# Two transformer layers with cross attention on one core: GpSimd's clears and band copies cut into pieces, some clears given to ScalarE, and a new static order

## The chip, the cores and the metric

The kernel runs on one core of one Trainium2 chip. A core has five engines with an instruction queue each: TensorE (PE in the profile, its weight loads PEld), VectorE (DVE), ScalarE (ACT), GpSimd (POOL) and SyncE (SP), which here only starts transfers between the chip's main memory and on-chip memory (SBUF). Matmul results land in eight banks of PSUM. An engine carries out its own queue in order, and engines wait for one another by semaphores. The metric is the device time of one execution in microseconds, lower is better; for the kernel before it is 586.23 us, the median of three runs.

## The reference, cut to what matters

Two layers follow each other on `x` of shape (4, 256, 160): four batches of 256 tokens, width 160. A layer is self attention, cross attention to a context of 64 tokens per batch, and a gated feed-forward part, each behind a layer norm and each added to `x`. There are 20 heads of 8 columns. Layer 0 is plain:

```python
h1 = _ln(x, n1_g, n1_b)
x = _attn(h1, h1, q1, k1, v1, o1_w, o1_b, heads) + x
h2 = _ln(x, n2_g, n2_b)
x = _attn(h2, context, q2, k2, v2, o2_w, o2_b, heads) + x
h3 = _ln(x, n3_g, n3_b)
a, g = jnp.split(h3 @ ff_w1 + ff_b1, 2, axis=-1)
x = a * jax.nn.gelu(g, approximate=False) @ ff_w2 + ff_b2 + x
```

Layer 1 has the same three parts, but rounds q, k and v to 8 bits with one scale for a whole tensor (`delta = max|x| / 127`), rounds the softmax weights to 8 bits with one scale as well, and uses the tanh form of gelu:

```python
q, k, v = fq_sym(x @ Wq), fq_sym(ctx @ Wk), fq_sym(ctx @ Wv)
w = fq_zero(softmax(scores * dh ** -0.5))
out = einsum('bhnm,bhmd->bhnd', w, v) @ Wo + bo
```

A scale over a whole tensor makes all four batches meet at one point before the attention of layer 1 can begin.

## The kernel before

All work is cut into tasks, each a stage and a key: attention `a` (0 and 1 are self and cross attention of layer 0, 2 and 3 those of layer 1) and batch `b`, with units of heads below that. The function `whole_plan()` builds one list of 816 tasks with a greedy rule. For each task that is ready it sums expected waiting on the engines (weights in `WAITING`), the length of the way that is left (`PER_WAY`) and two hand-set tables, `ADVANTAGE` and `SKEW`, and takes the cheapest. All engines then walk the same list and each issues its share of every task, so that the tables set the order on all five queues, and the rotation of the PSUM banks too.

The start of the kernel runs as follows for each batch. VectorE takes mean and variance (`variance`, L1383 and L1384), GpSimd makes the reciprocal deviation (`rstd`, L732 and L733), VectorE normalizes (`xn`, L1404), TensorE transposes (`norm`, L949), ScalarE scales into `hA` and `hB` (L1255, L1257), and TensorE projects to k or q (`projk`, `projq`, L961 and L962). A projection is split into three bf16 parts: ScalarE casts the first (L1266), VectorE makes the other two (L1423 to L1426). SyncE sends the parts to main memory (`sendk` L871, `sendq` L867) and fetches them back head by head into `KH` and `Q` (`fetchk` L907, `fetchq` L893), since heads have to lie in other partitions. A fetch of a batch waits until its send has landed. SyncE's queue holds, for batch 0 and then 1: sendk, fetchk, sendq, fetchq. Then come the scores (TensorE L1056, and a max over them by VectorE, L1541), the row maxima (`maxrow`, L1552 to L1556 and the transfer L916), the exponentials (TensorE L1097, ScalarE L1308) and their product with v (`pv`, L1143).

Rows 64 to 127 of `Q` and `KH` hold constants that must be in place before a fetch writes its own rows: `KH` and `KX` get ones from GpSimd, `Q` zeros. Batch 0 of `Q` and the whole of `V0` (a view of `v_rg`) are cleared by VectorE behind its first `xn` (L1412 to L1414); batches 1 to 3 of `Q` by GpSimd (L757). GpSimd also sends four bias rows (L749), clears `VX0` (L750) and other tiles, and later, between the `rstd` tasks of layer 0's end, clears tiles of layer 1: `VX1` and `kxpad` (L795, L796), `kpad` and `qpad` (L805, L802), `KB` (L809) and `V1` (L813). In layer 1's cross attention it copies the transposed k into bands of `KB` (L786), which the scores (TensorE L1060) wait for. Each clear of GpSimd is one instruction over up to 2560 elements of a partition:

```python
g.memset(Q[64:128, b, :, :].bitcast(F32), 0.0)      # L757, three of them
g.memset(KB[:, :, :].bitcast(F32), 0.0)             # L809
g.memset(V1[:, :, :, :].bitcast(F32), 0.0)          # L813
```

In layer 1 VectorE rounds q and k with one scale (`round`, L1471 and L1472), TensorE turns them, and ScalarE and VectorE copy the turned halves (L1275, L1499).

Of the kernel before, what the change touches and what calls it, by code (L numbers as in the profile page):

```python
# [50 lines left out]
WAITING = {"PE": 1.776, "ACT": 0.2575, "DVE": 0.3193, "POOL": 0.0885, "SP": 0.1277}  # L51
PER_WAY = 0.0439
ADVANTAGE = {("band", 3): 1.6, ("columns", 0): 1.7, ("context", 0): 13.3, ("ctxk", 1): -1.4, ("ctxk", 3): -0.2,
             ("ctxv", 1): 1.0, ("ctxv", 3): -7.4, ("down", 0): 1.8, ("down", 1): 0.4, ("even2", 2): -0.1,
             ("exp", 2): 3.0, ("exp2", 2): -0.8, ("fetchk", 0): 12.1, ("fetchk", 1): -0.5, ("fetchq", 0): 7.6,
             ("fetchq", 1): 1.2, ("gate", 0): -0.8, ("gate", 1): -1.0, ("gelu", 0): 1.4, ("gelu", 1): -1.6,
             ("load", 1): 8.2, ("load", 2): 5.8, ("load", 3): -0.2, ("load", 4): 8.0, ("lrow", 2): -0.5,
             ("lrow", 3): 0.2, ("maxrow", 0): -0.2, ("maxrow", 1): 2.1, ("maxturn", 2): 0.2, ("maxturn", 3): 1.9,
             ("norm", 1): 0.5, ("norm", 2): -0.8, ("norm", 3): 0.2, ("norm", 4): -2.8, ("norm", 5): -0.8,
             ("out1", 0): 0.6, ("out1", 1): 0.3, ("out1", 2): 1.7, ("out1", 3): 0.3, ("out2", 1): -0.2,  # L60
             ("out2", 2): -1.6, ("out2", 3): -0.1, ("out3", 0): 0.6, ("out3", 1): 0.3, ("out3", 2): -0.8,
             ("out3", 3): -1.2, ("parts", 2): 5.5, ("parts2", 3): -6.3, ("peak", 2): 2.1, ("peak", 3): -4.2,
             ("projk", 0): 1.3, ("projk", 2): 0.1, ("projq", 1): 0.4, ("projq", 2): -1.8, ("projq", 3): -6.4,
             ("projv", 0): -0.5, ("pv", 1): -0.3, ("pv", 3): 0.2, ("quant", 2): 0.5, ("quant", 3): -20.9,
             ("quantv", 2): 9.1, ("quantv", 3): 6.5, ("round", 3): 5.4, ("rows", 2): 0.4, ("rows", 3): -3.9,
             ("rstd", 0): -0.4, ("rstd", 1): 4.5, ("rstd", 2): -0.3, ("rstd", 3): 4.4, ("rstd", 4): -2.2,
             ("rstd", 5): -1.2, ("score", 2): 0.4, ("score", 3): 2.5, ("sendk", 0): 1.7, ("sendk", 1): 5.2,
             ("sendq", 0): -0.2, ("sendq", 1): -0.8, ("turn", 2): 1.8, ("wmax", 2): 0.8, ("wmax", 3): -0.8,
             ("xn", 0): -0.9, ("xn", 3): -0.1, ("xn", 4): 13.2, ("xn", 5): -0.8, ("zmin", 2): 3.0}
SKEW = {("ctxk", 3): -0.3, ("down", 0): -0.2, ("down", 1): 1.3, ("even2", 2): 0.1, ("fetchk", 1): -0.2,  # L70
        ("fetchq", 1): -0.3, ("gelu", 1): -0.5, ("lrow", 2): 0.4, ("maxrow", 1): 0.2, ("maxturn", 3): -0.1,
        ("norm", 0): -0.4, ("norm", 1): -0.1, ("norm", 2): -0.1, ("out1", 2): 1.9, ("out2", 1): 0.2, ("out3", 0): 0.1,
        ("out3", 1): 0.1, ("out3", 2): 0.1, ("out3", 3): -0.1, ("parts2", 2): -0.9, ("parts2", 3): -2.0,
        ("round", 2): -0.5, ("rows", 2): 0.4, ("rstd", 1): -0.5, ("rstd", 3): 1.1, ("rstd", 4): -0.7, ("rstd", 5): 0.2,
        ("score", 2): 0.1, ("sendk", 0): -1.9, ("turn", 3): 0.2, ("xn", 0): -2.2, ("xn", 2): -0.1, ("xn", 3): -0.4,
        ("xn", 5): -1.9}
# [423 lines left out]
def two_layers(nc, t, out):  # L500
# [29 lines left out]
    with ExitStack() as ctx:  # L530
# [184 lines left out]
        def _(pool):  # L715
# [955 lines left out]
```

## Time and profile before

| what | value |
|---|---|
| runs | 586.17, 586.23 and 589.85 us, median 586.23 us |
| the profiled execution | 589.04 us, its span on the core 587.3 us |
| mean granted TensorE clock | 0.843 of full speed |
| busy PE | 469.2 us (80%) |
| busy DVE | 344.4 us (59%) |
| busy ACT | 300.5 us (51%) |
| busy POOL | 66.6 us (11%) |
| transfers | 19.22 MB, mean 33 GB/s |

A share is an average over stages of unlike kind, so one reads the span in stretches: up to about 42 us the first k and q are made and fetched; to 72 us stand the first two batches' scores; to about 180 us layer 0's attention, then its cross attention and feed-forward part to 270 us; from there layer 1, with its meeting point at 270 to 290 us and that of its cross attention at 455 to 472 us. A line of the timeline has its start, its length, engine, line of the code, tiles, and in brackets how long the engine had been idle before it and for what.

### The profile page before, as it was taken

How to read it: one execution, taken by the hardware profiler on the slowest of the kernel's cores; microseconds unless marked ns; L12 is line 12 of the kernel's file. 1: busy time of each engine (PE TensorE's matmuls, PEld its weight loads, DVE VectorE, ACT ScalarE, POOL GpSimd, SP SyncE). 2: the span in 40 equal slices, each digit the busy share in tenths (PEclk: the TensorE clock that was granted, in tenths of full speed). 3: DMA queues.
4: the chain of work that ended last, by engine and by line, in shares of the span. 5: the costliest groups of instructions: out<-in, count | busy, mean ns of one | idle time of the engine just before them, and what ended most of it. 6: DMA issues, size and time to landing. Idle time of an engine off the chain costs nothing.

```text
span 587.3 us, 10383 instructions
## 1 busy us (share of the span) xinstructions
PE 469.2 (80%) x3929; PEld 324.0 (55%) x3929; DVE 344.4 (59%) x697; ACT 300.5 (51%) x513; POOL 66.6 (11%) x108
## 2 busy tenths in 40 slices
PE   3657767879899898898655988868999479689998
PEld 1434444656568697787412333334447466458887
DVE  6689915777537362355999553066674793565422
ACT  3310183527584626632403777779994238695221
POOL 5481000000001042022000000000011300001000
PEclk9976898989999998999955686755557689799999
DMA  3367642334230200003000000000000000000000
GB/s 97 63 125 178 158 92 30 59 77 71 55 72 1 69 4 1 1 1 84 2 1 1 1 1 1 2 1 1 2 1 1 1 3 1 1 2 1 13 11 23
DMA packets 17036, 19.22 MB, mean 33 GB/s; under 512 B 2156, under 2 KB 14796, under 8 KB 16988
## 3 DMA queue, kind: packets, MB, share of 16 engines
q1 hardware_dynamic: 16860, 18.56, 14.2%
q8 instruction: 33, 0.54, 0.4%
q14 instruction: 15, 0.12, 0.1%
q0 software_dynamic: 128, 0.00, 0.0%
HBM read 14.45 MB, written 3.85 MB: 31 GB/s over the span
## 4 chain that ended last, share of the span: by engine, by line
PE 55%; DVE 23%; ACT 10%; issue 7%; DMA 2%; POOL 2%; SPq 0%; ACTq 0%; DVEq 0%; POOLq 0%
PE bank L1143 7%; ACT E L1308 7%; DVE k_rg L1541 7%; PE bank L1199 6%; PE bank L1200 6%; PE bank L1211 5%; DVE mx L1541 3%; PE bank L1088 3%; PE bank L1168 3%; PE bank L1056 3%; PE bank L1136 3%; PE bank L1097 3%; PE bank L1188 2%; PE bank L1105 2%; PE bank L1189 2%
## 5 line engine op out<-in xcount | busy, mean ns | idle before, releaser
L1308 ACT ACTIVATE E<-bank,qs 128x1024 f32<-128x1024 f32 (+1 forms) x120 | 109.6, 986 | 18.9 <-PE bank L1088 14.4
L1541 DVE TENSOR_REDUCE mx<-bank 128x4 f32<-128x1024 f32 (+1 forms) x60 | 59.0, 1036 | 17.7 <-PE bank L1056 17.7
L1541 DVE TENSOR_REDUCE k_rg<-bank 128x4 f32<-128x1024 f32 (+1 forms) x60 | 58.9, 1043 | 15.3 <-PE bank L1042 14.6
L732 POOL TENSOR_SCALAR ve<-mv 128x2 f32<-128x2 f32 x24 | 5.9, 248 | 464.1 <-DVE mv L1384 464.0
L1308 ACT ACTIVATE E<-bank 128x1024 f32<-128x1024 f32 (+1 forms) x60 | 48.9, 883 | 11.9 <-PE bank L1097 7.4
L1563 DVE TENSOR_SCALAR kx_rg<-E 128x1024 bf16<-128x1024 f32 (+1 forms) x60 | 35.5, 604 | 24.1 <-ACT E L1308 19.4
L1199 PE MATMUL bank<-hA,F1A 128*128 128x256 f32 x160 | 48.2, 382 | 0.2 <-ACT hB L1257 0.2
L1200 PE MATMUL bank<-hB,F1B 96*128 96x256 f32 x160 | 47.7, 378 | 0.0
L1275 ACT COPY Q<-bank 128x768 bf16<-128x768 bf16 x28 | 22.0, 808 | 45.5 <-PE bank L1017 45.5
L1017 PE MATMUL bank<-identb,Q 128*128 128x128 bf16 x280 | 25.8, 254 | 20.5 <-DVE Q L1494 8.5
L1088 PE MATMUL bank<-Q 11*128 11x256 bf16 x320 | 33.9, 372 | 10.1 <-ACT E L1308 5.2
L1326 ACT COPY outT<-bank 128x256 f32<-128x256 f32 x80 | 28.2, 386 | 22.8 <-PE bank L1143 19.6
L1056 PE MATMUL bank<-k_rg,Q 125*128 125x256 bf16 x160 | 27.0, 312 | 15.5 <-DVE mx L1541 8.1
L1266 ACT CAST k_rg<-bank 80x512 bf16<-80x512 f32 x13 | 7.5, 579 | 57.1 <-PE bank L962 38.1
L1017 PEld LDWEIGHTS bank<-identb,Q 128*128 128x128 bf16 x280 | 20.8, 115 | 27.1 <-issue 22.3
L1211 PE MATMUL bank<-F,k_rg 128*128 128x160 f32 x160 | 28.3, 342 | 6.4 <-DVE k_rg L1651 6.4
L1404 DVE TENSOR_SCALAR xn<-x,mv,rs 128x160 f32<-128x160 f32 x48 | 23.2, 525 | 17.1 <-POOL rs L733 17.0
L1200 PEld LDWEIGHTS bank<-hB,F1B 96*128 96x128 f32 x160 | 30.3, 189 | 4.4
L1143 PE MATMUL bank<-E,selS 128*32 128x256 f32 x320 | 30.7, 519 | 1.8 <-ACT E L1308 1.8
L1211 PEld LDWEIGHTS bank<-F,k_rg 128*128 128x128 f32 x160 | 27.0, 223 | 7.5 <-issue 7.1
L1199 PEld LDWEIGHTS bank<-hA,F1A 128*128 128x128 f32 x160 | 28.7, 189 | 4.5 <-issue 1.0
L1622 DVE TENSOR_TENSOR x<-x,bank 128x320 f32<-128x320 f32 x24 | 11.7, 486 | 33.2 <-PE bank L1211 19.1
(200 smaller groups left out, 885.9 us busy)
## 6 DMA issues: line engine op xcount, KB each, us to landing
Q<-q_parts SPq DMA_DIRECT2D x24, 240.0 KB
q_parts<-k_rg SPq DMA_DIRECT2D x8, 240.0 KB, 3.7
k_rg<-k_parts SPq DMA_DIRECT2D x8, 160.0 KB
k_parts<-k_rg SPq DMA_DIRECT2D x5, 240.0 KB, 2.6
k_rg<-k_parts SPq DMA_DIRECT2D x4, 240.0 KB
k_rg<-k_parts SPq DMA_DIRECT2D x8, 80.0 KB
F1A<-in_L_xattn_ff_w SPq DMA_DIRECT2D x1, 640.0 KB, 6.2
F1A<-in_L_xattn_Wff SPq DMA_DIRECT2D x1, 640.0 KB, 4.3
```

The source lines that it names most:

```text
L1017: last = turn(o[:, g, 128 * i:128 * i + 128], src.rearrange("p h c -> p (h c)"), identb[:, :])
L1056: last = mm(o, Q[0:r, b, h, s], kt, start=True, stop=True)
L1088: last = mm(ps[k][:, N * j:N * j + N], KT[r, b, g, 128 * j:128 * j + 128], QT[r, b, g, :], start=True, stop=True)
L1143: last = mm(p[32 * k:32 * k + 32, 0:N], lhs, src[:, ring[k], N * j:N * j + N], start=first and j == 0, stop=final and j == 1)
L1199: mm(p[:, o:o + N], F1A[:, 128 * c:128 * c + 128], hA[:, tok], start=True, stop=False)
L1200: last = mm(p[:, o:o + N], F1B[:, 128 * c:128 * c + 128], hB[:, tok], start=False, stop=True)
L1211: last = mm(p[:, D * k:D * k + D], src[:, j, 128 * k:128 * k + 128], F2[:, j, :], start=j == 0, stop=j == FC - 1)
L1308: A(E[:, i % RING:i % RING + n, :], src, ACT.Exp, scale=SCALE if a < 2 else qs[:, a - 2, 8:9]).then_inc(*done)
L1326: copy(outT[a % 2][:, g, :], bank_of(stage, key)[:, 0:N]).then_inc(*release(stage, key))
L1404: last = V.tensor_scalar(xn[:, tile, :], x[:, tile, :], mv[:, tile, 0:1], rs[:, tile:tile + 1], ALU.subtract, ALU.mult)
L1541: V.tensor_reduce(dst, src, X, ALU.max, negate=True).then_inc(*release(stage, key))
L1563: V.tensor_scalar(EB[:, r % RING:r % RING + n, :], E[:, i % RING:i % RING + n, :], MAGIC, -MAGIC, ALU.add, ALU.add).then_inc(rounded, 1)
```

## The change

GpSimd's clears are written as several instructions over 320 (or 512) elements each: `F1B`, `VX1`, `kxpad`, `kpad`, `qpad`, `KB` and `V1`. Its four band copies over 1280 elements become twenty over 256. The clears of `Q` are made by ScalarE, batch 0 ahead of all its work and batches 1 to 3 behind its casts of projk (0, 0), projq (0, 0) and projk (0, 1); that of `V0` by ScalarE behind norm (0, 0). They read a one-column tile `zero`, repeated. GpSimd's second `rstd` moves behind the clears of `KX` and `VX0`. The four bias rows are sent by SyncE at the head of task `load 1`. The tables of numbers of the planner are new throughout.

```diff
-WAITING = {"PE": 1.776, "ACT": 0.2575, "DVE": 0.3193, "POOL": 0.0885, "SP": 0.1277}
+WAITING = {"PE": 1.5482, "ACT": 0.2575, "DVE": 0.3193, "POOL": 0.0871, "SP": 0.1327}
...
             pool.wait_ge(made_k, 3)
-            rstd(*rstds[1])
-            pool.wait_ge(made_w, 2)
-
-            for i, nm in ((3, "L0_xattn_o1_b"), (5, "L0_xattn_o2_b"), (9, "L1_xattn_bo1"), (11, "L1_xattn_bo2")):
-                pool.dma_start(WB[32:33, i, :], t[nm].rearrange("(a d) -> a d", a=1)).then_inc(b_in, 16)
             link(g.memset(VX0[:, :, :, :], 0.0))
...
-            for k in rstds[2:B]:
+            for k in rstds[1:B]:
                 rstd(*k)
-            for b in range(1, B):
-                g.memset(Q[64:128, b, :, :].bitcast(F32), 0.0).then_inc(made_q, 1)
-                pool.wait_ge(made_q, b)
...
-                        g.tensor_copy(KB[q].rearrange("p (g i) t -> p g i t", i=4)[:, :, r, :], KXT[q]
-                                      ).then_inc(band_in, 1)
-                        pool.wait_ge(band_in, r + 1)
+                        for k in range(G):
+                            g.tensor_copy(KB[q, 4 * k + r, :], KXT[q, k, :]).then_inc(band_in, 1)
+                            pool.wait_ge(band_in, G * r + k + 1)
...
-                    link(g.memset(KB[:, :, :].bitcast(F32), 0.0))
+                    for k in range(G):
+                        link(g.memset(KB[:, 4 * k:4 * k + 4, :].bitcast(F32), 0.0))
...
-                    g.memset(V1[:, :, :, :].bitcast(F32), 0.0).then_inc(made1, 1)
+                    for k in range(NT - 1):
+                        link(g.memset(V1[:, k, :, :].bitcast(F32), 0.0))
+                    g.memset(V1[:, NT - 1, :, :].bitcast(F32), 0.0).then_inc(made1, 1)
...
+                    if key == 1:
+                        sp.wait_ge(made_w, 2)
+                        for i, nm in ((3, "L0_xattn_o1_b"), (5, "L0_xattn_o2_b"), (9, "L1_xattn_bo1"),
+                                      (11, "L1_xattn_bo2")):
+                            sp.dma_start(WB[32:33, i, :], t[nm].rearrange("(a d) -> a d", a=1)).then_inc(b_in, 16)
...
+            def clear(b):
+
+                A(Q[64:128, b, :, :].bitcast(F32), zero[64:128, 0:1].unsqueeze(2).to_broadcast([64, H, N // 2]), ACT.Copy
+                  ).then_inc(made_q, 1)
+
+            act.wait_ge(zero_in, 1)
+            clear(0)
...
+                    if key == (0, 0):
+                        copy(V0[:, :, :, :].rearrange("p t h c -> p (t h) c"),
+                             zero[:, 0:1].unsqueeze(2).to_broadcast([128, 4 * H, 32])).then_inc(made_v, 1)
...
+                    if (stage, key) in (("projk", (0, 0)), ("projq", (0, 0)), ("projk", (0, 1))):
+                        clear(2 * b + 1 + (stage == "projq"))
...
-                        link(V.memset(V0[:, :, :, :], 0.0))
-                        V.memset(V0[:, :, :, DH:DH + 1], 1.0).then_inc(made_v, 1)
-                        V.memset(Q[64:128, 0, :, :].bitcast(F32), 0.0).then_inc(made_q0, 1)
```

On VectorE, at the start, behind the memsets that follow its first `xn`, there stood (k_rg is the place of the split parts; the first three k_rg rows belong to projk (0, 0)):

```order
L1412 MEMSET v_rg 128x2560
L1413 MEMSET v_rg 128x80
L1414 MEMSET Q 64x2560
L1383 BN_STATS st<-x 128x6
L1384 BN_AGGR mv<-st 128x2
L1383 BN_STATS st<-x 128x6
L1384 BN_AGGR mv<-st 128x2
L1404 TENSOR_SCALAR xn<-x,mv,rs 128x160 x2
L1423 TENSOR_TENSOR k_rg<-bank,k_rg 80x512
L1425 CAST k_rg<-k_rg 80x2x256
L1426 TENSOR_TENSOR k_rg<-k_rg 80x2x256
```

and there stands now:

```order
L1408 BN_STATS st<-x 128x6
L1409 BN_AGGR mv<-st 128x2
L1408 BN_STATS st<-x 128x6
L1409 BN_AGGR mv<-st 128x2
L1445 TENSOR_TENSOR k_rg<-bank,k_rg 80x512
L1447 CAST k_rg<-k_rg 80x2x256
L1448 TENSOR_TENSOR k_rg<-k_rg 80x2x256
L1429 TENSOR_SCALAR xn<-x,mv,rs 128x160 x2
```

The three memsets are gone, and the split of the first k stands ahead of `xn` of batch 1.

On ScalarE, behind its four copies of the first weights, the rows up to the transposed context (ctxT) and the next norm were these, where the two casts are those of projk (0, 0) and projq (0, 0):

```order
L1255 ACTIVATE hA<-bank,cols 128x256
L1257 ACTIVATE hB<-bank,cols 32x256
L1266 CAST k_rg<-bank 80x2x256
L1255 ACTIVATE hA<-bank,cols 128x256
L1257 ACTIVATE hB<-bank,cols 32x256
L1266 CAST k_rg<-bank 80x2x256
L1239 COPY cols<-bank 128x30
L1240 COPY cols<-bank 32x10
```

and are now:

```order
L1271 ACTIVATE hA<-bank,cols 128x256
L1273 ACTIVATE hB<-bank,cols 32x256
L1276 COPY v_rg<-zero 128x2560
L1280 COPY v_rg<-ones 128x80
L1289 CAST k_rg<-bank 80x2x256
L1236 ACTIVATE Q<-zero 64x2560
L1289 CAST k_rg<-bank 80x2x256
L1236 ACTIVATE Q<-zero 64x2560
L1255 COPY cols<-bank 128x30
L1256 COPY cols<-bank 32x10
```

Three clears came in, and norm (0, 1) went behind both casts; it now stands behind the columns and the context, six copies further on.

## Rows read from the trace of the kernel before

**Rows 1.** Windows: busy time (and instructions) per engine, PEclk, DMA share, GB/s.
```profile
0.00:42.00 42.00, 22.20 (x94) 15.08 (x95) 29.84 (x49) 12.49 (x30) 25.72 (x35) 0.92 0.44 94
42.00:72.00 30.00, 21.05 (x96) 11.41 (x94) 28.57 (x32) 1.29 (x3) 4.05 (x22) 0.77 0.74 172
320.00:400.00 80.00, 64.98 (x694) 28.21 (x698) 35.94 (x53) 61.49 (x73) 0.00 (x0) 0.67 0.00 1
```

**Rows 2.** Chain that ended last, at the start: start, length in us, what.
```profile
11.49 2.20 DVE v_rg L1412
...
14.53 2.19 DVE Q L1414
...
24.46 0.73 POOL rs L733
...
27.65 5.12 DMA q_parts<-k_rg
...
33.95 5.72 DMA k_parts<-k_rg
```

**Rows 3.** Timeline of all engines, 12 to 43 us.
```profile
12.21 0.58 ACT L1266 CAST k_rg<-bank 80x512 bf16<-80x512 f32 x1 [3.85 <-PE bank L962]
...
19.48 0.68 DVE L1423 TENSOR_TENSOR k_rg<-bank,k_rg 80x512 f32<-80x512 f32 x1
...
20.78 0.56 ACT L1255 ACTIVATE hA<-bank,cols 128x256 f32<-128x256 f32 x1 [7.99 <-PE bank L950]
...
23.85 1.76 SPq L907 DMA_DIRECT2D k_rg<-k_parts  x5
...
31.68 4.63 DVE L1404 TENSOR_SCALAR xn<-x,mv,rs 128x160 f32<-128x160 f32 x2 [1.20 <-POOL rs L733]
31.70 6.79 POOL L757 MEMSET Q<- 64x2560 f32 x3
32.79 1.12 SPq L893 DMA_DIRECT2D Q<-q_parts  x3
...
39.74 0.58 ACT L1266 CAST k_rg<-bank 80x512 bf16<-80x512 f32 x1 [6.31 <-PE bank L973]
...
42.97 11.39 DVE L1541 TENSOR_REDUCE mx<-bank 128x4 f32<-128x1024 f32 x10
```

**Rows 4.** Timeline, from the second batch's scores to the third's.
```profile
57.05 3.47 DVE L1541 TENSOR_REDUCE mx<-bank 128x4 f32<-128x1024 f32 x3
...
68.41 1.14 PE L961 MATMUL bank<-hA,WA 128*80 128x256 f32 x2 [1.70 <-DVE mx L1541]
...
71.68 2.17 PE L1097 MATMUL bank<-Q,k_rg 128*128 128x256 bf16 x16
...
94.64 0.60 PE L1056 MATMUL bank<-k_rg,Q 125*128 125x256 bf16 x4 [2.95 <-issue]
```

**Rows 5.** Groups by form: a ScalarE instruction from SBUF to SBUF.
```profile
L1367 ACT ACTIVATE k_rg<-k_rg 128x1280 f32<-128x1280 f32 x3 | 3.8, 1271 | 0.1
```

**Rows 6.** Timeline: `xn` alone, then `xn` beside the clear of V1.
```profile
250.57 0.63 DVE L1404 TENSOR_SCALAR xn<-x,mv,rs 128x160 f32<-128x160 f32 x2 [0.81 <-POOL rs L733]
...
270.88 2.62 DVE L1404 TENSOR_SCALAR xn<-x,mv,rs 128x160 f32<-128x160 f32 x2 [1.21 <-POOL rs L733]
270.91 2.23 POOL L813 MEMSET k_rg<- 128x2560 f32 x1
```

**Rows 7.** Timeline around the band copies, to layer 1's cross scores.
```profile
462.56 5.17 POOL L786 COPY k_rg<-v_rg 32x1280 bf16<-32x1280 bf16 x4 [8.59 <-DVE v_rg L1499]
...
464.07 1.22 DVE L1471 TENSOR_SCALAR k_rg<-k_rg,qs 128x320 f32<-128x320 f32 x1
...
471.25 3.82 PE L1060 MATMUL bank<-k_rg,Q 128*128 128x64 bf16 x80 [1.61 <-DVE Q L1499]
```

**Rows 8.** Timeline of GpSimd: short instructions.
```profile
43.95 0.37 POOL L768 MEMSET selX<- 128x320 f32 x1
...
47.00 0.29 POOL L778 CAST identb<-ident 128x128 bf16<-128x128 f32 x1
```

More of the change, by code:

```diff
@@ L46 @@
 UNITS = (10, 5, 10, 5)
-WAITING = {"PE": 1.776, "ACT": 0.2575, "DVE": 0.3193, "POOL": 0.0885, "SP": 0.1277}
+WAITING = {"PE": 1.5482, "ACT": 0.2575, "DVE": 0.3193, "POOL": 0.0871, "SP": 0.1327}
 PER_WAY = 0.0439
 ADVANTAGE = {("band", 3): 1.6, ("columns", 0): 1.7, ("context", 0): 13.3, ("ctxk", 1): -1.4, ("ctxk", 3): -0.2,
[L54 to L76, printed above, removed]
+             ("ctxv", 1): 1.0, ("ctxv", 3): -7.5, ("down", 1): 0.4, ("even2", 2): -0.1, ("exp", 2): 3.0,
@@ new lines @@
+             ("exp2", 2): -0.8, ("fetchk", 0): 11.1, ("fetchk", 1): -0.7, ("fetchq", 0): 7.6, ("gate", 0): -0.8,
+             ("gate", 1): -1.0, ("gelu", 0): 1.4, ("gelu", 1): -1.6, ("load", 1): 8.2, ("load", 2): 5.8,
+             ("load", 3): 0.9, ("load", 4): 8.0, ("lrow", 2): -0.5, ("lrow", 3): 0.2, ("maxrow", 0): -0.2,
+             ("maxrow", 1): 2.1, ("maxturn", 2): 0.2, ("maxturn", 3): 1.9, ("norm", 1): 0.5, ("norm", 2): -0.8,
[3 rows of a table added]
+             ("peak", 3): -4.2, ("projk", 0): 1.3, ("projk", 2): 0.3, ("projq", 0): -0.3, ("projq", 1): 0.4,
@@ new lines @@
+             ("projq", 2): -1.8, ("projq", 3): -6.4, ("projv", 0): -0.5, ("pv", 1): -0.3, ("pv", 3): 0.2,
+             ("quant", 3): -20.9, ("quantv", 2): 9.3, ("quantv", 3): -0.1, ("round", 3): 5.4, ("rows", 2): 0.4,
+             ("rows", 3): -4.1, ("rstd", 0): -1.2, ("rstd", 1): 9.9, ("rstd", 2): -0.3, ("rstd", 3): 4.4,
+             ("rstd", 4): -2.2, ("rstd", 5): -1.2, ("score", 2): 0.4, ("score", 3): 2.5, ("sendk", 1): 5.2,
+             ("sendq", 1): -0.8, ("turn", 2): 2.1, ("wmax", 2): 0.8, ("wmax", 3): -0.8, ("xn", 0): -4.5,
@@ new lines @@
+             ("xn", 5): -0.8, ("zmin", 2): 3.3}
+SKEW = {("ctxk", 3): -0.3, ("down", 0): -0.2, ("down", 1): 1.2, ("even2", 2): 0.1, ("fetchk", 0): 1.3,
+        ("fetchk", 1): -0.2, ("fetchq", 1): -0.3, ("gelu", 0): 0.1, ("gelu", 1): -0.5, ("lrow", 2): 0.4,
+        ("maxrow", 1): 0.2, ("maxturn", 3): -0.1, ("norm", 1): -0.1, ("norm", 2): -0.1, ("norm", 3): 0.1,
+        ("norm", 4): 0.4, ("out1", 2): 1.9, ("out2", 1): 0.2, ("out3", 0): 0.1, ("out3", 1): 0.1, ("out3", 2): 0.1,
+        ("out3", 3): -0.1, ("parts2", 3): -2.0, ("pv", 2): 0.1, ("round", 2): -2.4, ("rows", 2): 0.4,
+        ("rstd", 1): -0.5, ("rstd", 3): 1.1, ("rstd", 4): -0.9, ("rstd", 5): 0.2, ("score", 2): 0.1,
+        ("sendk", 0): -1.9, ("turn", 3): 0.2, ("xn", 0): -2.2, ("xn", 1): -0.1, ("xn", 2): -0.1, ("xn", 3): -0.4,
+        ("xn", 4): -0.4}
@@ L723, in _ @@
             g = nc.gpsimd
+            g.memset(zero[:, :], 0.0).then_inc(zero_in, 1)
+            pool.wait_ge(zero_in, 1)
             link(g.memset(ones[:, :], 1.0))
@@ L763, in _ @@
             for lo, hi in ((32, 64), (64, KP)):
-                link(g.memset(F1B[lo:hi, :], 0.0))
+                for k in range(4):
+                    link(g.memset(F1B[lo:hi, FF // 2 * k:FF // 2 * (k + 1)], 0.0))
             link(g.memset(am[:, :, :, :], 0.0))
@@ L887, in _ @@
                     sp.wait_ge(sent[0], on_way[0])
[L888 removed]
+                    sp.wait_ge(made_q, b + 1)
                     if a == 1:
```

29 lines of the change are left out of this document (19 added, 10 removed), and 3 rows, old and new, of the table ADVANTAGE.

## The prediction

> **What bounds the kernel now.** I read the stretches first [rows 1]. Up to 42 us no engine is full: VectorE is busy 29.8 us, TensorE 22.2, the transfers take 0.44 of their engines. From 42 to 72 us VectorE is busy 28.6 of 30 us: it is the bound. Later TensorE and ScalarE share the load, and no POOL work counts. So the start is a chain, and the next view is the chain that ended last. There the reader sees VectorE's two long memsets, of 2.20 and 2.19 us, with small gaps about them: from 11.49 to 16.72 us VectorE does nothing else [rows 2]. Meanwhile the first k is ready: ScalarE's cast ends at 12.79 us, but VectorE starts its half of the split at 19.48 [rows 3]. This is 6.7 us late, and SyncE's whole queue (sendk, fetchk, sendq, fetchq, for batch 0, then 1) hangs on it: fetchk is issued at 23.85, fetchq at 32.79, and the sends of q and k behind them take 5.12 and 5.72 us to land [rows 2, 3]. The first score max starts at 42.97 us [rows 3].
>
> The third view is the timeline beside GpSimd's clears. Two instructions of `xn` take 0.63 us alone, and 2.62 us beside the 2.23 us clear of V1 [rows 6]; beside the three clears of Q they take 4.63 us, the length of two clears with their gap [rows 3]. At the band copies VectorE's rounding takes 1.22 us where it starts behind a copy [rows 7]. So a waiting VectorE instruction is let in when the GpSimd instruction ahead of it ends, and not before. All the rest of the span is relative: behind the start no step waits for a fixed time, and a shift of the first scores by s us arrives at the end as s us, if nothing new fills it.
>
> **The change, part by part.** The sum is made against the span of 587.3 us (an execution of 589.04 us, which is 2.8 us above the median of 586.23); I then take it from the median.
>
> *The start.* With the memsets gone, VectorE is free by 11.49 us at the latest, the variance of batch 1 takes about 1 us, and the split of the first k starts at 12.8: 6.7 us earlier. fetchk would be issued at 17.1. Then q: ScalarE now has clears. An ACT instruction over 1280 elements from SBUF takes 1.27 us [rows 5] and a cast over 512 takes 0.58 [rows 3], 0.9 ns for each further element, so 2560 elements take 2.4 us by these two, and 2.19 if ScalarE is as fast as VectorE's memset [rows 2]. I take 2.2. Batch 0's clear lies in the wait for the first weights; that of V0 lies between norm (0, 0) and the cast at 12.21, where ScalarE sat idle 3.85 us [rows 3]; the next one runs from 12.8 to 15.0 beside TensorE's projection of q, and the one behind it to about 18.2. So q's send is ready at about 18.1, and SyncE issues it at 18.9, behind fetchk. From fetchk's issue to the landing of sendq it was 8.9 us (23.85 to 32.77) [rows 2, 3]. If the transfers are full in it, fetchq goes at 26.0, 6.8 us earlier, and sendk (0, 1) right behind.
>
> The other route to the scores is longer. The columns and the context (2.3 us of copies on ScalarE) now stand ahead of norm (0, 1), which so starts at about 20.5 us, where it was 20.78 [rows 3]: nothing gained there. Behind it come projk (0, 1) (3.3 us on TensorE at its lower clock, as 68.41 to 71.68 shows [rows 4]), cast and split to about 27.4 us; then variance, `rstd` and `xn` of batch 2 to 30.0; norm and projk (0, 2) to 34 or 35.5; and the cast that was at 39.74 [rows 3] stands at 34.0 to 35.5, 4.2 to 5.7 us earlier. The stall of 4 us in `xn` of batch 3, which this route had, is gone with GpSimd's clears of Q. The later of both routes decides: between 4.2 and 6.7 us. I take **5.3 us**, since the second route is last by my times.
>
> *The scores.* The first batch's maxima end at 54.36 and the next begin at 57.05 [rows 3, 4]; between lies the split of q (0, 2), 1.9 us, and a wait of 0.8. The split goes behind six of the second batch's maxima, so it is no gain, but the wait is: **0.5 us** of it (0 to 0.8). Then the order takes projq (0, 3) out from ahead of the exponentials. It held TensorE from 68.41 to 71.68 [rows 4], and its first instruction had waited for a bank that an exponential can now take. The first four exponentials still need banks from the last maxima, so not all 3.3 us come: **2.8 us** (0 to 3.3). Its new place is behind the last exponential of batch 0; the 2.95 us for which TensorE waits ahead of the third batch's scores [rows 4] cover its 1.9 us at full clock. If that cover is gone, 1.9 us come back.
>
> *V1's clear.* It lies on the chain at layer 1's meeting point: `xn` of the last batch, norm, k, its peak. Pieces of 320 elements take 0.37 us [rows 8] and 0.06 between them. `xn`, two instructions, then waits for two pieces, as it waited for two clears before: 0.07 + 2 x 0.43 = 0.9 us in place of 2.62. **1.7 us** (1.0 to 2.0). The pieces last to 274.4 in place of 273.1, and quantv, which needs V1, is far behind. KB, qpad and kpad have the same form but TensorE has other work there: nothing.
>
> *The bands.* A copy over 1280 takes 1.25 us (5.17 us for four with gaps [rows 7]), a cast over 128 takes 0.29 [rows 8]: 0.83 ns an element and 0.18 fixed, so 0.40 us for 256 and 0.46 with the gap. Twenty take 9.2 us, to 471.8. The scores began at 471.25 [rows 7], so the bands become their last wait: **0.5 us lost**, though rounding loses its stalls. With no fixed cost the bands end at 468.7 and the scores gain 1.6; with VectorE's instructions let in between pieces at a cost to GpSimd they end at 473, 1.8 lost. A page of the Trainium skill speaks to the same price: GPSIMD Engine Reference, section 3.1, has 1.03 cycles an element and a dispatch for each instruction; at its 1.2 GHz I estimate 0.15 us fixed, 8.6 us for twenty, and no loss. The difference is below what can be measured.
>
> *The rest.* The bias rows cost SyncE 1.2 us ahead of the loads, where it has slack until the row maxima; GpSimd loses 2.2 us of issuing that stood ahead of `rstd` (0, 2). Load 3 and the projv and quant tasks that moved I cost at nothing, plus or minus 1.
>
> Sum: 5.3 + 0.5 + 2.8 + 1.7 - 0.5 = 9.8 us. 587.3 becomes 577.5, and the median 586.2 becomes 576.5.
>
> **The rivals.**
> *The start gives less.* If the transfers are the bound (0.74 of their time busy from 42 to 72 us, at 172 GB/s [rows 1]), or projq (0, 3) costs its 1.9 us in its new place, the parts of the start and of the scores shrink to 4.2 + 0 + 0.9. With the rest that is 6.3, and 580 us; with ScalarE's clears 1 us dearer each, three of them ahead of norm (0, 1), it is 583. For it: ScalarE is the new last engine at 20 us. Against: the fetched bytes were spread over more time than they need (0.44 busy to 42 us).
> *More than the sum.* All upper bounds: 6.7 + 0.8 + 3.3 + 2.0 + 1.6 + 1 = 15.4, 571 us. For it: each stage had small waits, and the new order removes some that I cost at nothing.
> *The pieces don't free VectorE.* GpSimd might start its next piece before VectorE is let in, every time. The Trainium skill (SBUF — State Buffer, "Who interferes with whom") says that whoever issues first holds the shared ports for the whole instruction; by that rule alone this could be. Here it would take away the 1.7 us and cost the rounding up to 2 us at the bands: 580. Against it: `xn` got its first instruction in between two clears that were 0.06 us apart [rows 3].
> *Slower.* A new order gives TensorE another pattern of pauses, and with it another clock. From 320 to 400 us the granted clock was 0.67 and TensorE busy 65 of 80 us [rows 1]. At its lower level of 0.5 the same work takes 87 us: 7 us more if all pauses are filled, 22 if none. From a mean clock of about 0.54 there, with half of the pauses filled, all of the gain is spent; at 0.5 it is about 591 us. Against it: those tasks stand in the same order as before.
>
> **How the numbers follow.** The forecast, about 574 to 579.5 us by itself, has 0.55; the start giving less 0.20; more than the sum 0.13; the pieces not freeing VectorE 0.07; slower 0.05. One per cent, about what a measurement of this kernel can tell from no change, is 5.9 us: faster is below 580.4. That has the forecast, the larger gain, some half of the two lesser ones: 0.82. The same has the rest of these and part of the clock: 0.14. Slower 0.04. The range leaves out the largest clock case and the tails: 570 to 582.5.
>
> **What would show it.** Right: VectorE's first split at about 12.8 us; fetchq at 24 to 26; the first score max at 36.5 to 38.5; the first exponential at 61 to 64; `xn` of batch 3 in layer 1 below 1.2 us; the first cross scores of layer 1 behind GpSimd, not VectorE. Wrong: ScalarE's clears at 3 us or more; TensorE waiting for ScalarE from 16 to 21 us and still in the scores; a PE clock below 0.6 from 310 to 390 us; band pieces above 0.5 us; the third batch's scores waiting less than 1 us for their k and yet later than 87 us.

## The result, and the profile after

Over 16 runs the changed kernel takes 582.30 us at the median (579.0 to 585.86), the kernel before 586.87 us (584.24 to 591.8); the ratio is 0.9914, 95% interval [0.9887, 0.9941]. Two further sets of runs of the unchanged pair, below, give 0.9895 and 0.9873. So the change makes the kernel 5.0 to 7.5 us faster by these ratios, about 6, where 9.7 us were forecast. (A ratio leaves out executions more than 1.5% above the fastest of their kernel: three of six of projq3_back and five of six of first_before, below, so that their medians, taken over all executions, are less sure than the others.) The profiled execution has a span of 577.4 us, 9.9 below that of before, which looks like the forecast; why these 9.9 us are not what the change gives is the main question.

The windows of [rows 1] again, from the kernel after (us, then busy time and instructions of PE, PEld, DVE, ACT, POOL, PEclk, DMA share, GB/s):

```profile
0.00:42.00 42.00, 23.43 (x106) 15.27 (x107) 25.21 (x52) 23.57 (x34) 21.31 (x52) 0.92 0.56 111
42.00:72.00 30.00, 20.71 (x133) 11.84 (x131) 22.67 (x26) 7.33 (x11) 0.78 (x5) 0.77 0.53 140
320.00:400.00 80.00, 64.28 (x684) 30.28 (x681) 36.34 (x58) 63.26 (x76) 0.00 (x0) 0.66 0.01 1
```

ScalarE is busy for 23.6 us up to 42 us, where it was 12.5. From 320 to 400 us the granted clock is 0.66 (0.67 before).

The timeline of the start answers to [rows 3] (start, length, engine, line, operation, and in brackets the idle time ahead with what ended it):

```profile
2.08 2.33 ACT L1236 ACTIVATE Q<-zero 64x2560 f32<-64x2560 f32 x1
8.24 2.31 ACT L1276 COPY v_rg<-zero 128x2560 f32<-128x2560 f32 x1
12.04 0.58 ACT L1289 CAST k_rg<-bank 80x512 bf16<-80x512 f32 x1 [1.08 <-PE bank L971]
12.64 2.33 ACT L1236 ACTIVATE Q<-zero 64x2560 f32<-64x2560 f32 x1
12.65 0.69 DVE L1445 TENSOR_TENSOR k_rg<-bank,k_rg 80x512 f32<-80x512 f32 x1 [0.78 <-ACT k_rg L1289]
15.61 2.33 ACT L1236 ACTIVATE Q<-zero 64x2560 f32<-64x2560 f32 x1
16.94 1.76 SPq L916 DMA_DIRECT2D k_rg<-k_parts  x5
20.15 0.55 ACT L1271 ACTIVATE hA<-bank,cols 128x256 f32<-128x256 f32 x1
24.98 0.69 DVE L1445 TENSOR_TENSOR k_rg<-bank,k_rg 80x512 f32<-80x512 f32 x1 [7.45 <-ACT k_rg L1289]
26.52 1.12 SPq L902 DMA_DIRECT2D Q<-q_parts  x3
```

The first split starts at 12.65 us (19.48 before), fetchk at 16.94 (23.85), fetchq at 26.52 (32.79). The clears cost ScalarE 2.31 to 2.33 us each. Behind them it is the new late engine, with norm (0, 1) at 20.15 us, and VectorE then waits 7.45 us for it.

The timeline up to the exponentials, which answers to [rows 4]; the first group of maxima starts at 37.01 us:

```profile
49.64 2.72 PE L1065 MATMUL bank<-k_rg,Q 125*128 125x256 bf16 x12 [3.46 <-DMA Q<-q_parts]
50.69 3.49 DVE L1563 TENSOR_REDUCE mx<-bank 128x4 f32<-128x1024 f32 x3 [2.29 <-PE bank L1065]
63.30 1.20 PE L1106 MATMUL bank<-Q,k_rg 128*128 128x256 bf16 x8 [0.54 <-DVE mx L1563]
66.21 0.92 PE L1106 MATMUL bank<-Q,k_rg 128*128 128x256 bf16 x4 [1.72 <-DVE mx L1563]
67.34 1.01 PE L1106 MATMUL bank<-Q,k_rg 128*128 128x256 bf16 x4 [0.21 <-DVE mx L1563]
68.45 1.02 ACT L1333 ACTIVATE E<-bank 128x1024 f32<-128x1024 f32 x1 [0.20 <-PE bank L1106]
87.85 0.60 PE L1065 MATMUL bank<-k_rg,Q 125*128 125x256 bf16 x4 [2.71 <-issue]
```

The first exponential's matmul starts 8.4 us earlier than before (63.30 against 71.68), but TensorE then waits twice more for VectorE's maxima. Before, all four ran in one piece, to 73.85 us [rows 4]; now the fourth ends at 68.35, 5.5 us earlier. ScalarE is done with its fourth exponential at 69.47 us. In the timeline of before, VectorE's last group of maxima and ScalarE's first four exponentials are:

```profile
67.14 4.60 DVE L1541 TENSOR_REDUCE mx<-bank 128x4 f32<-128x1024 f32 x4
72.38 3.77 ACT L1308 ACTIVATE E<-bank 128x1024 f32<-128x1024 f32 x4
```

There VectorE is busy with the last maxima to 71.74 us, beside the projection of q (0, 3), and ScalarE ends its fourth exponential at 76.15. The third batch's scores are 6.8 us earlier (87.85, 94.64).

The two later places, `xn` beside the clear of V1 [rows 6] and the bands [rows 7]; the rows are of the timelines of VectorE, of GpSimd and of TensorE:

```profile
262.03 0.91 DVE L1429 TENSOR_SCALAR xn<-x,mv,rs 128x160 f32<-128x160 f32 x2 [1.21 <-POOL rs L737]
```
```profile
262.05 2.90 POOL L816 MEMSET k_rg<- 128x320 f32 x7
```
```profile
451.71 9.09 POOL L784 COPY k_rg<-v_rg 32x256 bf16<-32x256 bf16 x20 [9.11 <-ACT v_rg L1300]
```
```profile
460.95 2.24 PE L1069 MATMUL bank<-k_rg,Q 128*128 128x64 bf16 x39 [4.11 <-POOL k_rg L784]
```

`xn` takes 0.91 us in place of 2.62. The twenty copies take 9.09 us, and the cross scores now wait for them.

### The profile page after: what moved, and what is told of

Read it like the earlier page. It is cut to its first block, busy times and chain, and to the rows that moved or that the text cites. A ratio compares the mean times of both kernels' runs of the same rounds, so it can differ in the third digit from the quotient of the medians.

```text
span 577.4 us, 10436 instructions
## 1 busy us (share of the span) xinstructions
PE 462.1 (80%) x3929; PEld 321.3 (56%) x3929; DVE 330.1 (57%) x694; ACT 313.3 (54%) x519; POOL 64.7 (11%) x153
## 4 chain that ended last, share of the span: by engine, by line
PE 53%; DVE 20%; ACT 10%; issue 7%; DMA 6%; POOL 2%; SPq 1%; ACTq 0%; DVEq 0%; POOLq 0%
PE bank L1152 7%; ACT E L1333 7%; DVE k_rg L1563 6%; PE bank L1208 6%; PE bank L1209 6%; PE bank L1220 5%; DVE mx L1563 4%; PE bank L1097 3%; PE bank L1177 3%; PE bank L1145 3%; DMA q_parts<-k_rg 3%; PE bank L1106 3%; PE bank L1065 2%; PE bank L1197 2%; PE bank L1114 1%
## 5 line engine op out<-in xcount | busy, mean ns | idle before, releaser
L1097 PE MATMUL bank<-Q 11*128 11x256 bf16 x320 | 32.3, 353 | 11.1 <-ACT E L1333 5.7
L1351 ACT COPY outT<-bank 128x256 f32<-128x256 f32 x80 | 28.1, 386 | 19.8 <-PE bank L1152 16.3
L1220 PE MATMUL bank<-F,k_rg 128*128 128x160 f32 x160 | 26.7, 329 | 7.3 <-DVE k_rg L1673 7.3
L1152 PE MATMUL bank<-E,selS 128*32 128x256 f32 x320 | 29.4, 500 | 3.1 <-ACT E L1333 2.5
L1065 PEld LDWEIGHTS bank<-k_rg,Q 125*128 125x128 bf16 x160 | 16.1, 109 | 28.1 <-issue 12.6
L1383 ACT ACTIVATE k_rg<-bank,cols 128x256 f32<-128x256 f32 x25 | 11.9, 475 | 36.1 <-PE bank L1209 36.1
L1220 PEld LDWEIGHTS bank<-F,k_rg 128*128 128x128 f32 x160 | 25.6, 213 | 8.6 <-issue 8.1
```

The lines of the kernel that those rows point to most:

```text
L1065: last = mm(o, Q[0:r, b, h, s], kt, start=True, stop=True)
L1097: last = mm(ps[k][:, N * j:N * j + N], KT[r, b, g, 128 * j:128 * j + 128], QT[r, b, g, :], start=True, stop=True)
L1152: last = mm(p[32 * k:32 * k + 32, 0:N], lhs, src[:, ring[k], N * j:N * j + N], start=first and j == 0, stop=final and j == 1)
L1220: last = mm(p[:, D * k:D * k + D], src[:, j, 128 * k:128 * k + 128], F2[:, j, :], start=j == 0, stop=j == FC - 1)
L1351: copy(outT[a % 2][:, g, :], bank_of(stage, key)[:, 0:N]).then_inc(*release(stage, key))
```

## The experiments

Below, a landmark is the start of one task in a profile, such as `rstd` (3, 0) on GpSimd or a first maximum on VectorE. The times of landmarks are read from each profile's timeline. Kernels that are cut short also store x where they end and wait for the transfers under way, which their diffs leave out.

**The pair again.** No edit.

> The kernel before once more, unchanged, to see how its executions spread and with which TensorE clock. Theory A (the gain of 9.9 us between the two profiled spans is real, and the medians of many executions, 586.9 and 582.3, differ by less because executions of either kernel differ in the granted clock): the spans of this kernel follow its clock, with about 587.3 us at 0.843, and its usual clock is higher than 0.843. Theory B (the profiled execution before was merely a slow draw, 2.2 us above its median, and the new one a fast draw, 2.9 us below): spans scatter without the clock, and a second profile of before has the early landmarks (first score maximum at 42.97, first exponential at 71.68) at other times.

> The changed kernel once more, unchanged. Theory A: first score maximum at 37.0 us and first exponential at 63.3 again, within 0.3 us, so that the 8 us of the start are there in each execution, while the span is 577 to 584 by the clock between 300 and 450 us. Theory B: the early landmarks move by some us from one execution to the next.

Measured: c_before 586.27 us (582.81 to 590.36, 12 runs), ratio 1.0006 [0.998, 1.0031]; c_after 579.6 us (576.25 to 584.01, 8 runs), ratio 0.9895 [0.9858, 0.9931]. The change is real. Executions of one kernel scatter by about 2 us (standard deviation) and go with their mean granted clock: over 31 executions of before, the time falls by 1.9 us for each 0.01 of clock (correlation -0.62), over the first 16 of after by 2.3 (-0.82); in the 12 of c_before the link is weak (0.8 us, -0.29).

**Code and order apart.** old_tables is the changed kernel with the two tables of before, new_tables the reverse:

```diff
-WAITING = {"PE": 1.5482, "ACT": 0.2575, "DVE": 0.3193, "POOL": 0.0871, "SP": 0.1327}
+WAITING = {"PE": 1.776, "ACT": 0.2575, "DVE": 0.3193, "POOL": 0.0885, "SP": 0.1277}
...
```

> All edits of the code (pieces, ScalarE's clears, bias rows from SyncE), with the planner's tables of before, so the order is that of before. Theory 1 (the clears carry the start): VectorE still splits the first k behind xn of batch 1, but 5 us earlier; 4 to 6 us of the start come, V1's 1.7, and the bands take 0.5 to 1 back: 580 to 582 us. Rival (the order carries it, since without it ScalarE's clears and xn of batch 1 stand ahead of the first sends): 585 us or more.

> The code of before with the new tables alone. Theory 1: the order was searched for other costs at the start; the memsets of VectorE still hold the first split until 16.8 us, so 2 to 3 us are gained by the move of projq (0, 3) and of xn (0, 1), 584 us. Rival (the order carries the gain): below 581 us.

Measured: old_tables 584.41 us, ratio 0.9954 [0.9922, 0.9985]; new_tables 585.84 us, 1.0014 [0.9981, 1.0047]. The clears and pieces alone give some 2.7 us (0.9 to 4.6), the order alone nothing, both about 6. In new_tables the first maximum starts at 42.65 us (42.97 before): with the memsets still on VectorE and GpSimd, this order doesn't make the start shorter. In old_tables it starts at 37.89.

**Cut after layer 0.** Both kernels with the list of tasks ended ahead of layer 1's first scale:

```diff
     plan = whole_plan()
+    plan = plan[:plan.index(("peak", (2, "k")))]
```

> The kernel before with its list of tasks cut off ahead of layer 1's first scale (peak of k), and the x that layer 0 leaves stored as output: layer 1 from there on is left out. Four profiles of whole kernels put the first maximum of layer 1 at 290.9 and 291.8 us before and at 280.8 and 279.7 after. Theory A (layer 0's gain is there in each execution, and layer 1 gives some of it back): this one takes about 281 us in its many executions, with little spread, and the cut kernel after 10 to 12 us less. Theory B (the profiles were lucky draws): 5 to 6 us between the two, as between the medians of the whole kernels.

> The changed kernel cut off at the same place, layer 1 from its first scale on left out. Theory A: 10 to 12 us less than the cut kernel before. Theory B: 5 to 6 us less.

Measured: 276.74 us (275.91 to 280.1, 6 runs) and 271.45 us (269.93 to 273.11, 4 runs): 5.3 us between the medians, 6.0 between the shortest. In the full profiles the same place is 8.9 us apart (rstd (3, 3) at 269.84 and 260.98). So the difference between two profiles overstates the gain already here.

**V1's clear in one instruction again**, in the changed kernel:

```diff
-                    for k in range(NT - 1):
-                        link(g.memset(V1[:, k, :, :].bitcast(F32), 0.0))
-                    g.memset(V1[:, NT - 1, :, :].bitcast(F32), 0.0).then_inc(made1, 1)
+                    g.memset(V1[:, :, :, :].bitcast(F32), 0.0).then_inc(made1, 1)
```

> The changed kernel with V1 cleared in one instruction again. By my step on V1: xn of the last batch takes 2.6 us again and layer 1's first maximum comes 1.7 us later; the median 1.7 us up. Rival (the sums of such steps don't reach the end of the kernel): the landmark moves, the median by less than 0.5 us.

Measured: 583.59 us (579.42 to 589.87), ratio 0.9971 [0.9936, 1.0006]. The timelines of v1_long, VectorE and GpSimd:

```profile
259.38 2.62 DVE L1427 TENSOR_SCALAR xn<-x,mv,rs 128x160 f32<-128x160 f32 x2 [1.21 <-POOL rs L737]
```
```profile
259.40 2.23 POOL L815 MEMSET k_rg<- 128x2560 f32 x1
```

From rstd (3, 3) to layer 1's first maximum it takes 21.5 us in v1_long, 19.78 in all three profiles of the changed kernel, 21.1 in before (269.84 to 290.93). The pieces are worth 1.7 us there, and the change as a whole gained 1.3. The times say more: the median of v1_long is 1.3 to 4.0 us above those of the changed kernel, and by the ratios it is 3.3 to 5.7 us, each uncertain by 2 to 3 us. What the rest of it would be is not shown. This profile's span, 577.5 us, is nevertheless as short as that of after. The windows from 205 to 250 us of after and of v1_long say why:

```profile
205.00:250.00 45.00, 39.75 (x233) 34.69 (x232) 18.20 (x49) 22.81 (x46) 13.14 (x31) 0.92 0.01 2
```
```profile
205.00:250.00 45.00, 39.75 (x251) 34.40 (x250) 19.72 (x52) 24.99 (x52) 13.71 (x32) 1.00 0.01 2
```

TensorE is as busy in both, but its clock is 0.92 in one and 1.00 in the other, where it gets through 251 matmuls in place of 233. The way from rstd (3, 0) to rstd (3, 2) takes 44.7 us in after and 41.3 in v1_long. It differs between executions of one kernel: before has 44.8 and half_before 41.8, and a third profile of the changed kernel (after_2, below) has 41.3, at a clock of 1.00.

**A start made later.** Four more clears on GpSimd, for which SyncE waits ahead of its first load:

```diff
+            for k in range(4):
+                link(g.memset(KX[64:128, :, :].bitcast(F32), 0.0))
+            g.memset(unused[:, :], 0.0).then_inc(late, 1)
...
+            sp.wait_ge(late, 1)
             sp.dma_start(x[:, 0:2, :], xv[:, 0:2, :])
```

> The changed kernel with all work held back at the start by four more clears on GpSimd of 2.23 us each, on which SyncE waits ahead of its first transfer: about 9.1 us. Theory C (what the clock grants depends on the engines' work alone): the spans are those of the changed kernel plus 9.1, and the mean clock apart from the idle start is the same. Rival (it depends on the time since the start too, so that a kernel that starts layer 1 ten us earlier meets it otherwise): the span grows by less than 7 or more than 11 us, and the windows from 290 us on have another clock.

Measured: 591.01 us (586.64 to 593.54, 6 runs), ratio 1.0109 [1.0061, 1.0156]. The first maximum starts at 46.31 us, 9.3 later than in after, and the median is 8.7 to 11.4 above those of the changed kernel; by the ratios it is 11.4 to 13.8 us. So a shift of the whole start does arrive at the end undiminished, and a gain at one landmark that is lost later was not a shift of everything. Whether more than the shift arrives, which was the second case of the expectation (more than 11 us), stays open: the granted clock from 329 to 409 us was 0.61 in late9, and 0.67, 0.59 and 0.69 in the three profiles of the changed kernel, so one profile can't tell.

**Third profiles, and two parts undone.** projq3_back moves three tasks of the fourth batch back to where they stood, bands4 has the four long copies:

```diff
+    moved = [(stage, (0, 3)) for stage in ("projq", "sendq", "fetchq")]
+    plan = [task for task in plan if task not in moved]
+    at = plan.index(("exp", (0, False, 0, 0)))
+    plan = plan[:at] + moved + plan[at:]
```

```diff
-                        for k in range(G):
-                            g.tensor_copy(KB[q, 4 * k + r, :], KXT[q, k, :]).then_inc(band_in, 1)
...
+                        g.tensor_copy(KB[q].rearrange("p (g i) t -> p g i t", i=4)[:, :, r, :], KXT[q]
+                                      ).then_inc(band_in, 1)
```

> The kernel before, unchanged, with a third profile of it. Theory B (a profiled execution is one draw out of executions that lie some 2 us about their mean, and both profiles of the kernel before were long draws): median 586 to 587, the profiled span anywhere from 582 to 588, about 585 most likely; where the span is short, the stretch from rstd (3, 0) to rstd (3, 2) is near 41.5 us with the granted clock at 1.00 throughout, where it is long it is near 44.7 us with 10 us windows below 0.9. Theory A (a profile of the kernel before is always long, so that the 9.9 us between the profiles are real): span 587 to 589 again with 44.7 us in that stretch.

> The changed kernel, unchanged, with a third profile of it. Theory B: median 579.5 to 582, ratio 0.988 to 0.993, the profiled span anywhere from 576 to 583. Theory A: span 577 to 578 again. Both: first score max at 36.8 to 37.0 us and first exponential at 62.9 to 64.4, since the start runs at a fixed clock.

> The changed kernel with the tasks projq, sendq and fetchq of (0, 3) ahead of the first exponential again, where they stood before the change; nothing else moves. The prediction's step (2.8 us gained by taking it away from there): first exponential 2.4 to 3.3 us later than in the changed kernel, and the whole 2 to 3 us longer, ratio 0.993 to 0.997. Rival (what the exponentials gain there is given back at the third batch's scores, where projq (0, 3) now stands): first exponential later by as much, the third batch's scores and rstd (1, 0) later by under 1 us, and the whole within 1 us of the changed kernel, ratio 0.989 to 0.991.

> The changed kernel with the band copies in four long instructions again, the other clears in pieces. By the prediction's term the copies end at 4 x 1.25 plus gaps, 5.2 us in place of 9.1, the scores of cross attention of layer 1 no longer wait for GpSimd, and the whole is 0.5 us shorter (0 to 1.8), ratio 0.5 us below that of the changed kernel. Rival (the rounding's stalls behind a long copy cost as much as the bands' length): no difference, under 0.5 us either way. Either is at the limit of what can be measured; the profile tells by what the first score's matmul of that stage waits for.

Measured: before_2 586.09 us, ratio 0.9997 [0.9963, 1.0031]; after_2 579.77 us (6 runs), 0.9873 [0.9837, 0.9909]. The profiled spans are 590.0 and 576.1 us, 13.9 apart. Three times the profiled execution of before was long (589.04, 590.36, 591.73 us; in the last two sets the longest of 12), and that of after was average or short (579.4, 580.14, 578.11). Why it falls so again and again isn't settled. The clocks of before_2 and after_2, windows from 320 to 400 us:

```profile
320.00:400.00 80.00, 68.91 (x666) 30.35 (x665) 32.88 (x48) 57.21 (x67) 0.00 (x0) 0.56 0.00 1
```
```profile
320.00:400.00 80.00, 65.06 (x685) 30.05 (x677) 35.73 (x58) 62.62 (x76) 0.00 (x0) 0.66 0.01 1
```

The granted clock in this stretch was 0.67 in the first profile of before and 0.56 in its third. The way from the load of ScalarE's table (ACT_TABLE_LOAD) ahead of layer 1's first exponentials to rstd (4, 0) took 101.2 and 106.1 us: one kernel, 5 us apart.

projq3_back took 583.63 us at the median, with two executions at 575.5 and 575.9 and four from 583 to 586.8 (ratio 0.9842 [0.9779, 0.9905], from the three shortest); neither number says much. Its profile says more. TensorE's timeline there:

```profile
61.53 0.60 PE L974 MATMUL bank<-hA,WA 128*80 128x256 f32 x2
61.96 0.60 PE L975 MATMUL bank<-hB,WB 96*80 96x256 f32 x2
62.40 0.59 PE L974 MATMUL bank<-hA,WA 128*80 128x256 f32 x2
62.83 0.59 PE L975 MATMUL bank<-hB,WB 96*80 96x256 f32 x2
63.26 0.60 PE L1110 MATMUL bank<-Q,k_rg 128*128 128x256 bf16 x4
65.14 0.60 PE L1110 MATMUL bank<-Q,k_rg 128*128 128x256 bf16 x4 [1.27 <-DVE mx L1567]
```

projq (0, 3) stands ahead of the exponentials again, and takes 1.7 us at full clock; before it took 3.3 [rows 4]. Behind it TensorE waits for VectorE's maxima all the same, and the first exponential on ScalarE starts at 63.96 us (63.99 in after). The expectation's 2.4 to 3.3 us later did not come. From the second batch's first maximum to the end of the fourth exponential it takes 19.28 us here, 18.77 or 18.78 in the three profiles of the changed kernel, and 19.1 to 19.8 in the three of before.

bands4: 579.64 us, ratio 0.9864 [0.9829, 0.99], against 579.77 for after_2. TensorE's timeline in bands4, then GpSimd's:

```profile
458.90 4.32 PE L1069 MATMUL bank<-k_rg,Q 128*128 128x64 bf16 x78 [1.51 <-DVE Q L1521]
```
```profile
450.30 5.17 POOL L783 COPY k_rg<-v_rg 32x1280 bf16<-32x1280 bf16 x4 [9.11 <-ACT v_rg L1300]
```

The first score again waits for a copy of VectorE's (L1521), no longer for GpSimd. From the first copy to the first score: 8.60 us in bands4, 9.24 in after, 8.69 in before (462.56 to 471.25). The pieces lose 0.6 us, too little for the medians.

**Cut after the first two batches.** The four kernels with the list ended ahead of rstd (1, 1), without the fourth batch's scores:

```diff
     plan = whole_plan()
+    plan = [k for k in plan[:plan.index(("rstd", (1, 1)))] if k[0] != "score" or k[1][1] < 3]
```

> The kernel before, cut short: its list of tasks ends ahead of rstd (1, 1), and the scores of the fourth batch in layer 0 are left out too, so that only the start and the self attention of the first two batches of layer 0 remain, and x is stored from there. Its profile should have the first score max at 42.9 us, the first exponential at 72.4 and rstd (1, 0) near 99, and executions within 1 us of each other.

> The changed kernel, cut in the same place. By the landmarks of the full profiles (rstd (1, 0) at 97.7 to 100.0 before, 90.8 to 94.1 after) its median is 6 to 7.5 us below that of first_before. By the prediction's sum up to here (5.3 + 0.5 + 2.8) it would be 8.6 us. If the gain of the start were lost already among the exponentials, it would be 5 us or less.

> projq3_back (the changed kernel with projq, sendq and fetchq of (0, 3) ahead of the first exponential), cut in the same place. The prediction's term of 2.8 us says: its median is 2 to 3 us above that of first_after. The profile of projq3_back says (first exponential at 63.96 in place of 62.9 to 64.0, TensorE there waits for VectorE's maxima anyway): within 1 us of first_after.

> old_tables (the changed kernel with the two tables of before, so the old order of tasks), cut in the same place. By its full profile (first score max at 37.89, rstd (1, 0) at 93.7) it is 0.5 to 2.5 us above first_after: the clears give the most, the order the rest. If the order were what frees the exponentials (2 us at the first one), 2.5 us or more.

Measured, medians: first_before 129.18 us (126.39 to 133.47, 6 runs), first_after 124.1 us (124.0 to 125.1, 4), first_projq3 124.0 us (123.8 to 125.6, 5), first_old_tables 125.6 us (124.5 to 126.8, 5). The start and the exponentials give 5.1 us together, near the third case of the expectation and below what the landmarks of the full profiles say. first_before scatters by 7 us where 1 was expected, so this difference is poorly known: the spans of the two profiles of the pair, 126.8 and 122.3 us, are 4.5 apart, the shortest executions, 126.4 and 124.0, only 2.4. The place of projq (0, 3) gives nothing (-0.1 us). The clears alone give 3.6 us of the 5.1, the order 1.5. rstd (1, 0) in GpSimd's timelines of first_before and first_after:

```profile
96.90 0.22 POOL L733 TENSOR_SCALAR ve<-mv 128x2 f32<-128x2 f32 x1 [49.63 <-DVE mv L1391]
```
```profile
92.06 0.22 POOL L737 TENSOR_SCALAR ve<-mv 128x2 f32<-128x2 f32 x1 [49.27 <-DVE mv L1416]
```

4.8 us apart. The first maxima of this pair are 4.5 us apart (41.73 and 37.20 us), where the profiles of before, c_before, before_2 and half_before have 42.9 to 43.1. The timelines show why. In first_before the send of k (0, 1) lands 0.4 us earlier (the cast of ScalarE that waits for it starts at 39.33 us, before: 39.74), and VectorE's CAST in the last split ahead of the maxima starts at 40.67 us, just ahead of GpSimd's clear of `F1B` at 40.74, and takes 0.42 us. In before it starts at 41.08, behind that clear (40.88), and takes 1.24; in c_before, before_2 and half_before it takes 1.03 to 1.27. In after, with `F1B` in pieces, it takes 0.42, in c_after 0.64. So up to 0.8 of the 6.0 us at the start is one more long clear that is gone.

The landmarks of all profiles answer to the exponentials too. From the end of the first batch's maxima to rstd (1, 0) it takes 43.5 to 45.7 us in the five profiles that have before's start (before, c_before, before_2, half_before, first_before; mean 44.6), 42.6 to 45.8 in the seven that have the changed one (after, c_after, after_2, half_after, first_after, v1_long, bands4; mean 44.1), and 44.4 and 44.1 in projq3_back and first_projq3. The new order gives about 0.5 us there, less than the profiles scatter.

## Why the prediction was right or wrong

*The start (5.3 us): right in size.* The split (12.65 us for 12.8), fetchk (16.94 for 17.1) and the first maximum (37.0, in 36.5 to 38.5) came as said, fetchq half a microsecond late (26.5 for 26.0), and ScalarE's clears took 2.3 us for 2.2. The first maximum is 6.0 us earlier in the full profiles, 4.5 in the cut pair. Of the 6.0, 0.8 come from VectorE's cast beside the clear of `F1B`, which is not in the prediction's sum, so that its own routes gave about 5.2. The second route, over ScalarE's norm (0, 1), is last, as forecast: it started 0.6 us earlier than before and VectorE waits for it.

*The second batch's wait (0.5 us): right in size, not in its working.* The gain grows from 6.0 us at the first batch's maxima to 6.4 at the second's. But the wait did not go: the split of 1.9 us left from between them, and VectorE is idle there for 2.29 us in place of 0.90, since TensorE waits 3.46 us for the fetched q. The prediction had not named this transfer. VectorE's idle time there is 0.32 to 2.77 us in the seven profiles of the changed start, so the term differs from one execution to the next by more than its size.

*projq (0, 3) taken from ahead of the exponentials (2.8 us): wrong, it gives 0 to 0.5.* This is the step that failed. Its sign, the first exponential at 61 to 64 us, came true (63.3); its gain did not. The prediction gave 0 as the lower bound, "the first four exponentials still need banks from the last maxima", and then took almost the upper one. In the changed kernel the first exponential is indeed early, but the fourth waits for the last maxima, as the rows at 66.21 and 67.34 us show. In before, VectorE had worked at the last maxima until 71.74 us, while TensorE did projq (0, 3) from 68.41 to 71.68: some 1.8 of those 3.3 us (see below) lay beside a wait that was there anyway. With projq (0, 3) back in its place, the fourth exponential ends 0.5 us later (19.28 us for 18.78 behind the second batch's first maximum), and the cut kernel is no longer: first_projq3 against first_after, -0.1 us.

One part of it is not tested. In these two kernels projq (0, 3) ran at full clock, 1.7 us, and in before at the lower one, 3.3 us. In old_tables, which has before's order, it ran near full clock from 64.04 to 65.84 us, and the stretch to the end of the fourth exponential took 17.65 us in place of 19.10. So up to 1.5 us of before's time there (an estimate from these two) was the clock. In the changed kernel this doesn't show: one more split stands between VectorE's last maxima (63.07 to 64.93 us), and the stretch is 18.78.

*V1 (1.7 us): right*, 0.91 us for `xn` where 0.9 was forecast, and 1.3 to 1.7 us between its landmarks. *The bands (-0.5 us): right*, -0.6; the twenty took 9.09 us for 9.2. By the estimate that the prediction worked out from the Trainium skill (GPSIMD Engine Reference, section 3.1) they would have taken 8.6 and cost nothing; the trace doesn't bear this out. The page gives 1.03 cycles an element; its figure for the dispatch, some 156 ns, stands for VectorE, and for GpSimd the table names the steps without a figure. As to the rule in the Trainium skill (SBUF — State Buffer, "Who interferes with whom"): VectorE got in between two GpSimd pieces, with 0.91 us for two `xn`, so the rival that rested on it fell.

*The sum.* With measured terms it is 5.1 for start, wait and exponentials, plus 1.3, less 0.6: 5.8 us, and three sets of runs give 5.0, 6.2 and 7.5. The 5.1 are the least sure term; the landmarks of the full profiles (6.0 and 0.5) would make it 6.5 and the sum 7.2, and the pair cut after layer 0, which has part of V1's gain in it, gives 5.3. Of the 4.0 us between the forecast's 9.8 and 5.8, 2.8 are the term of projq (0, 3), 0.7 the start and its wait, 0.5 V1 and the bands. The sum needs no part for the order of the tasks further on, but a part of 1 or 2 us, either way, would not be seen in it: for the clears alone the same terms give 3.6 + 1.3 - 0.6 = 4.3 us, and old_tables 2.7.

*The clock.* The rival "slower" did not come: 0.66 for 0.67 from 320 to 400 us in the first profiles. But the same stretch was 0.56 in a third profile of before. The prediction's sum did not rest on such a draw, but its bounds are made of the terms alone and leave out the 2 us by which executions scatter. The rival "the start gives less" (580 to 583 us) had the size right. Of its causes the transfers show in one wait only, that of 3.46 us for q (they are busy for 0.53 of the time from 42 to 72 us, where it was 0.74), and moving projq (0, 3) from its old place to its new one changed nothing in the cut kernel. It was the gain at its old place that was missing.

## What to carry to other kernels

A task on an engine that waits anyway is worth little when it is moved: ask whose result the last of the instructions behind it needs, not the first. Here TensorE's first exponential was 8.4 us earlier and its fourth 5.5; the second batch's maxima had been 6.4. And where one profile differs from another of the same kernel by several us, two profiles agreeing with the sum confirm nothing; compare stretches of fixed length, or cut both kernels short and time many executions of the piece.

## What was not expected of the hardware

- The same program had a granted clock of 0.92 or 1.00 from 205 to 250 us and of 0.56 or 0.67 from 320 to 400 us in different executions, worth 3.4 and 5 us.
- GpSimd's short pieces follow each other so closely that eight pieces of V1 take 3.3 us where one instruction took 2.23, and still let both `xn` instructions through in 0.91 us.
- ScalarE fills 2560 elements in 2.33 us over 64 partitions and in 2.31 over 128: 64 more partitions cost nothing. With VectorE's memset of as many at 2.19 us [rows 2], either engine can clear at nearly the same price.
- A short VectorE cast (80x512) took 0.42 us where it started 0.07 us ahead of GpSimd's clear of 32x1280, and 1.03 to 1.27 us in four profiles in which it started behind it. The same two instructions came in either order, by 0.4 us in the landing of a transfer.
